# A convolutional-attention block on one core: rolled image loop, two more lead steps and a new order of the mixed stage

## The chip, the cores and the metric

The kernel runs on one core of a Trainium2 chip, which has five engines with instruction streams of their own: TensorE (PE, matmuls into PSUM), VectorE (DVE), ScalarE (ACT), GpSimd (POOL) and SyncE (SP, which here issues transfers). They meet through semaphores alone. The metric is the device time of one launch in microseconds, the median of the runs.

## The reference, cut to what matters

Eight images of 32 x 32 positions with 96 channels go through three residual steps. The shapes are B = 8, T = 1024 positions, C = 96, 6 heads of 16, 4 experts with 384 hidden units, of which the two with the highest probability count.

```python
def _L0_conv_ref(x, qkv_w, qkv_b, proj_w, proj_b, rel_pos_h, rel_pos_w):
    ...
    attn = jnp.einsum('bqd,bkd->bqk', q * SCALE, k)
    rel_h = jnp.einsum('bhwc,hkc->bhwk', r_q, Rh)
    rel_w = jnp.einsum('bhwc,wkc->bhwk', r_q, Rw)
    attn = attn.reshape(b * NH, h, w, h, w) + rel_h[:, :, :, :, None] + rel_w[:, :, :, None, :]
    ...
    attn = jax.nn.softmax(attn, axis=-1)
    out = jnp.einsum('bqk,bkd->bqd', attn, v)
    ...
x = x + _L0_conv_ref(_gn(x), ...)          # attention with relative positions
t = t + _L1_attn_ref(_ln_t(t), ...)        # causal attention
t = t + _L1_ffn_ref(_ln_t(t), ...)         # 4 experts, GELU, the best two weighted
```

## The kernel before, in words

Images pass through a software pipeline. One turn of it (image `it`) is: `attention(it, 1)`, the causal attention of image it; `attention(it, 0)`, the first attention of the next image; `norm`; and `mix(it)`, in which the experts of image it run together with the projection, the normalisation, the q, k and v of the second layer and the first row maxima of the next image. The turns are `None` (the prologue's image), 0, 1 to 5, 6 and 7. `kind_of` (L169) names them first, second, body, pre and last. Each engine has its own function for each stage and runs them in the same sequence.

**Attention.** A score tile of 128 keys by 1024 queries is made in `psT` (two slots), ScalarE's exp takes it to `probs`, and matmuls with the values add up in `psOM`. The exponent needs a row maximum beforehand: TensorE also makes all scores the other way round in `psS` (two banks, `max_scores`, L591), VectorE reduces each (L1279), and the negated maxima reach an operand row by a small transfer. These maximum steps for the next pair of heads are spread between the score tiles. In the causal attention, `LEAD` of them are done ahead of the first score tile (in `attention`, TensorE's part, with `skip` for those already done); the rest of the pair's 24 steps is spread.

**The mixed stage.** Its order stands in a table, `MIX`, as words that each engine reads from left to right; each engine does what concerns it of a word. The words that matter:
- u0 to u11: `up`, TensorE makes the hidden tile in a slot of `psT` (L755), ScalarE's Gelu takes it (L1063)
- d0 to d11: `down`, TensorE's product with w2 in `psS` (L769); after every third, ScalarE's `expert_out` (L1071)
- b0 to b3: `back`, TensorE transposes an expert's output into `psOM` (L787), and VectorE's eight operations add it, weighted, to x2 (L1390, `expert_add`)
- R0 to R3: `rel`, the relative-position products in `psOM` (L564, L566). Rn needs `rel_free` from all L before it, R3 thus from L5
- H0 to H7 and L0 to L7: two for each R. H (`rel_high`, L1046 and L1047) is ScalarE's copy of the leading part out of `psOM`; L (`rel_low`, L1408) is VectorE's subtraction that yields the rest. b0 needs all of them, since it writes `psOM`
- V0, V1: `val`, the values of the second layer (L550, stored by ScalarE at L940)
- m0 to m15: `max`, the first pair's scores in `psT` (L800, L803), reduced by VectorE (L1381)
- tmax: the transpose of these maxima (L850), after which the next causal attention begins

A psT slot is free again when the fill two before has been taken. SyncE's `slots1` reloads `qr` for the next layer once R3 has read it; m0 waits for that transfer.

Images 1 to 5 are written out as plain Python loops, so all instructions stand one after another in each engine's stream, and each wait compares a semaphore with a constant that `upto` computes (L196).

Of the kernel before, what the change touches and what calls it, by code (L numbers as in the profile page):

```python
# [13 lines left out]
B, HS, WS, C = 8, 32, 32, 96  # L14
# [34 lines left out]


STAGES = ("p_gn", "p_qkv0", "gn", "attn1", "p_rel", "lead", "turn", "last_turn", "attn0", "qkv0", "attn0b", "norm", "mix")
LEAD = 6
QKV_AT = 2 * NT + 2


# [17 lines left out]
def seq(text):  # L73

    names = {"u": "up", "d": "down", "b": "back", "m": "max", "R": "rel", "H": "rhi", "L": "rlo", "v": "val0", "V": "val", "q": "qk"}
    return [(names.get(w.rstrip("0123456789"), w.rstrip("0123456789")), int(w.lstrip("abcdefghijklmnopqrstuvwxyzRHLV") or 0))
            for w in text.split()]


MIX = seq("gate gates u0 u1 R0 d0 H0 L0 H1 L1 v0 u2 d1 v1 ln den R1 u3 d2 u4 H2 L2 u5 res H3 d3 nrm L3 u6 d4 d5 tr R2 H4 L4 q0 q1 lev V0 "  # L80
          "d6 V1 H5 L5 u7 u8 R3 d7 H6 L6 H7 L7 u9 b0 d8 b1 u10 m0 m1 m2 m3 d9 m4 m5 m6 u11 m7 m8 m9 d10 m10 m11 b2 d11 m12 m13 m14 m15 b3 tmax")


def there(stage, kind):

    if stage in ("p_gn", "p_qkv0", "p_rel"):
        return kind == "first"
    if stage == "last_turn":
        return kind == "last"
    if stage in ("gn", "qkv0", "rel"):  # L90
        return kind in ("first", "second", "body")
    if stage in ("attn1", "turn", "norm", "a"):
        return kind != "first"
    return kind != "last"


def parts(kind):

    return [p for p in ("rel", "a", "next_mix") if there(p, kind)]


def part_of(what):

    return "a" if what[0] in ("up", "down", "back", "gate", "gates") else "rel" if what[0] in ("rel", "rhi", "rlo", "val0") else "next_mix"


def steps(stage, kind):
    return [x for x in MIX if part_of(x) in parts(kind)]

# [59 lines left out]
def kind_of(it):  # L169

    if it is None:
        return "first"
    return "body" if not isinstance(it, int) else {0: "second", B - 2: "pre", B - 1: "last"}.get(it, "body")


def incs(sem, stage, kind):

    table = INCS[sem]
    if stage == "mix":
        return sum(table.get(p, 0) for p in parts(kind))  # L180
    return table.get(stage, 0) if there(stage, kind) else 0
# [14 lines left out]
def upto(sem, it, stage, n):  # L196


    kind = kind_of(it)
    here = START + before(sem, stage, kind) + n  # L200
    if it is None:
        return here
    here += total(sem, "first")
    if kind == "second":
        return here
    if kind == "last":
        return here + total(sem, "second") + (B - 3) * PER[sem] + total(sem, "pre")
    return it * PER[sem] + (total(sem, "second") - PER[sem] + here)
# [12 lines left out]
def next_layer0(it):  # L221

    return kind_of(it) in ("first", "second", "body")
# [21 lines left out]
def build(nc, x_tok, x_t, consts, hots, masks, w_qkv0, b_qkv0, w_p0, b_p0, rel_h, rel_w, w_qkv1, w_p1, gate_w, gate_b,  # L245
          w1, b1, w2, b2, out):
    with ExitStack() as ctx:
# [46 lines left out]
        dve_chain = sems["dve_chain"]  # L294
# [101 lines left out]
        def _(sp):  # L396
# [68 lines left out]
            def attention1(it):  # L465

                if next_layer0(it):
                    load_x(it + 2)
                for p in range(PAIRS):
                    gather(it, 1, p)  # L470

            def attention0(it, row):

                sp.wait_ge(t_free, upto("t_free", it, "attn0", 0))
                sp.dma_start(x0[:, :, :], x_tok[row]).then_inc(x0_in, 16)
                gather(it, 0, 0)
                if next_layer0(it):
                    spill_levels(it, "qkv0")
                gather(it, 0, 1)
                if next_layer0(it):  # L480
                    spill_wide(it, "qkv0")
                    operands0(slice(0, 4))
                gather(it, 0, 2)
                if next_layer0(it):
                    operands0(slice(4, NH))
                slots1(it)

            def store(it, row):

                sp.wait_ge(y_free, upto("y_free", it, "mix", NE))  # L490
                sp.dma_start(out[row], x2[:, :, :]).then_inc(out_done, 16)
# [8 lines left out]
            attention1(0)  # L500
            attention0(0, 1)
            store(0, 0)
            for it in range(1, B - 2):
                attention1(it)
                attention0(it, it + 1)
                store(it, it)
# [10 lines left out]
        def _(pe):  # L517
# [86 lines left out]
            def attention(it, layer):  # L604
# [46 lines left out]
                if layer == 1:  # L651
                    pe.wait_ge(l1_in, upto("l1_in", it, "attn1", 0))
                    for fill in range(LEAD):
                        max_scores(it, st, fill)
                for p in range(PAIRS):

                    next_q = layer == 0 and p == 1 and next_layer0(it)
                    skip = LEAD if layer == 1 and p == 0 else 0
                    ahead = [(st, f) for f in range(p * n + skip, (p + 1) * n)] if p + 1 < PAIRS else []
# [228 lines left out]
            attention(0, 1)  # L888
            attention(0, 0)
            mix(0)  # L890
            for it in range(1, B - 2):
                attention(it, 1)
                attention(it, 0)
                mix(it)
# [20 lines left out]
        def _(act):  # L915
# [208 lines left out]
            attention(0, 1)  # L1124
            attention(0, 0)
            mix(0)
            for it in range(1, B - 2):
                attention(it, 1)
                attention(it, 0)
                mix(it)  # L1130
# [9 lines left out]
        @block.gpsimd  # L1140
        def _(pool):
            def level3(it, stage):
                for s in range(1 if stage == "mix" else 2):
                    pool.wait_ge(lvl2, upto("lvl2", it, stage, s + 1))
                    nc.gpsimd.tensor_tensor(split[:, s, 2, :], res_of[s][0:C, :], split[:, s, 1, :],  # L1145
                                            ALU.subtract).then_inc(lvl3, 1)

            def den(it):

                g = nc.gpsimd  # L1150
                pool.wait_ge(il0, upto("il0", it, "turn", 1))
                g.tensor_tensor(lb[:, :], lb[:, :], il[:, :], ALU.mult).then_inc(pool_chain, 1)
                pool.wait_ge(pool_chain, upto("pool_chain", it, "turn", 1))
                g.tensor_tensor(lb[:, :], lb[:, :], il[:, :], ALU.mult).then_inc(pool_chain, 1)
                g.tensor_tensor(att[0:C, :], il[:, :], il[:, :], ALU.add).then_inc(pool_chain, 1)
                pool.wait_ge(pool_chain, upto("pool_chain", it, "turn", 3))
                g.tensor_tensor(il[:, :], att[0:C, :], lb[:, :], ALU.subtract).then_inc(pool_chain, 1)
                pool.wait_ge(pool_chain, upto("pool_chain", it, "turn", 4))
                g.tensor_tensor(att[0:C, :], il[:, :], au[:, :], ALU.mult).then_inc(att_ready, 1)

            for ones in (xg[C:C + 1, :], xnt[C:C + 1, :], xf[C:C + 1, :], att[C:C + 1, :], kr[C:C + 1, :, :],
                         kb[C:C + 1, :, :].bitcast(F32)):
                nc.gpsimd.memset(ones, 1.0).then_inc(ones_set, 1)
            level3(None, "p_qkv0")
            level3(None, "qkv0")
            level3(None, "mix")
            den(0)
            level3(0, "qkv0")
            level3(0, "mix")
            for it in range(1, B - 2):  # L1170
                den(it)
                level3(it, "qkv0")
                level3(it, "mix")
            den(B - 2)
            level3(B - 2, "mix")
# [3 lines left out]
        def _(dve):  # L1179
# [34 lines left out]
            count = {}  # L1214

            def link(it, stage, ins):

                key = (it, stage)
                count[key] = count.get(key, 0) + 1
                ins.then_inc(dve_chain, 1)  # L1220
                dve.wait_ge(dve_chain, upto("dve_chain", it, stage, count[key]))
# [231 lines left out]
            def attention0(it):  # L1453
                per = PER_PAIR[0]
                if next_layer0(it):
                    ahead = per + per * 5 // (5 * (NT - 2))
                    maxima(it, "attn0", range(ahead))
                    for s in range(2):
                        residual(it, "qkv0", 0, s)
                    maxima(it, "attn0", range(ahead, 2 * per))  # L1460
                else:
                    maxima(it, "attn0", range(2 * per))
# [16 lines left out]
            attention0(0)  # L1479
            norm(0)  # L1480
            mix(0)
            for it in range(1, B - 2):
                attention1(it)
                attention0(it)
                norm(it)
                mix(it)
# [5 lines left out]
            den(B - 1, "last_turn")  # L1492
            norm(B - 1)
            mix(B - 1)
            for (it, stage), n in count.items():
                assert incs("dve_chain", stage, kind_of(it)) == n, (stage, it, n)


# [63 lines left out]
```

## Time and profile before

| | before |
|---|---|
| median of 3 runs | 2108.4 us (2106.8 to 2109.1) |
| the profiled execution | 2109.1 us |
| its span | 2107.2 us |
| mean granted TensorE clock | 0.942 |
| TensorE busy | 1847.2 us, 88% |
| VectorE busy | 1248.2 us, 59% |
| ScalarE busy | 1119.8 us, 53% |
| GpSimd busy | 144.7 us, 7% |
| transfers | 110.98 MB, mean 53 GB/s |

In a table of stretches each row has the stretch in us from the span's start, its length, and the busy time (with the number of instructions) of PE, PEld (weight loads), DVE, ACT and POOL, then the granted TensorE clock as a share of full speed, the share of the DMA engines, and GB/s. A timeline row has its start and length in us, the engine, the line, the operation, what it writes and reads, and how many instructions are merged in it. The busy share is an average over stages. A row of the timeline or of a table of stretches belongs to one stage; the column in brackets at a row's end tells how long its engine had been idle just before and what ended that.

### The profile page before, as it was taken

To read this page: it belongs to the slowest core of one execution; us is meant where nothing else is said; L and a number is where in the kernel's file an instruction comes from. 1 tells how busy PE (TensorE), PEld (TensorE's weight loads), DVE (VectorE), ACT (ScalarE), POOL (GpSimd) and SP (SyncE) were. 2 spreads that over 40 slices of the span, in tenths; PEclk is the share of its full clock that TensorE was granted. 3 is DMA by queue.
4 is the path that set the end of the run, shared out by engine and by line. 5 is a ranking of instruction groups with operands and counts; after the bars stand their busy time and mean duration, and the time that the engine had idled before them with its cause. 6 is when DMAs were issued, how large, how long until landed. Compare 5 with 4: busy or idle time off the path is not lost.

```text
span 2107.2 us, 25342 instructions
## 1 busy us (share of the span) xinstructions
PE 1847.2 (88%) x9408; PEld 742.6 (35%) x9408; DVE 1248.2 (59%) x2508; ACT 1119.8 (53%) x1423; POOL 144.7 (7%) x69
## 2 busy tenths in 40 slices
PE   2697589998899988998899988999889988999858
PEld 1132233343234433343333432344333433334323
DVE  5671676546764667636765467636676466744631
ACT  2256345674456744675456744567345745555433
POOL 3000002000020000200020000200002000200000
PEclk7599599999999999999999999999999999999979
DMA  6416400354016320263003440163202630002100
GB/s 139 58 35 110 75 12 19 86 66 83 11 30 116 68 39 18 51 101 68 21 19 86 66 83 11 30 116 70 37 19 51 101 68 15 17 11 59 27 11 8
DMA packets 55699, 110.98 MB, mean 53 GB/s; under 512 B 17686, under 2 KB 18903, under 8 KB 54040
## 3 DMA queue, kind: packets, MB, share of 16 engines
q1 hardware_dynamic: 54040, 109.06, 27.5%
q8 instruction: 75, 1.23, 0.3%
q10 hardware_dynamic: 1536, 0.30, 0.1%
q14 instruction: 48, 0.39, 0.1%
HBM read 61.82 MB, written 34.60 MB: 46 GB/s over the span
## 4 chain that ended last, share of the span: by engine, by line
PE 68%; DVE 18%; ACT 5%; DMA 4%; issue 3%; SPq 1%; POOL 1%; ACTq 0%; DVEq 0%; POOLq 0%
PE psOM L645 16%; PE psS L591 12%; PE psT L620 8%; DVE mx L1279 8%; PE psT L621 7%; PE psT L755 6%; PE psS L769 4%; PE psT L623 4%; DVE mrow L1381 3%; PE psT L541 3%; DVE qb L1408 2%; DVE x L1390 1%; PE psT L550 1%; DMA qr<-negb 1%; PE psT L800 1%
## 5 line engine op out<-in xcount | busy, mean ns | idle before, releaser
L1006 ACT ACTIVATE probs<-psT 128x1024 f32<-128x1024 f32 (+7 forms) x768 | 622.7, 837 | 524.3 <-PE psT L621 258.2
L1279 DVE TENSOR_REDUCE mx<-psS 128x1 f32<-128x512 f32 (+3 forms) x1152 | 704.9, 643 | 286.2 <-PE psS L591 217.2
L621 PE MATMUL psT<-qb,kb 97*128 97x512 f32 x768 | 415.6, 585 | 0.0
L645 PE MATMUL psOM<-probs,v 128*32 128x512 f32 (+3 forms) x2688 | 383.3, 558 | 11.6 <-ACT probs L1006 11.6
L591 PE MATMUL psS<-ka,qa 128*128 128x512 bf16 x768 | 298.8, 400 | 38.9 <-DVE mx L1279 19.8
L620 PE MATMUL psT<-qa,ka 128*128 128x512 bf16 x768 | 296.8, 386 | 11.8 <-DVE resid L1268 5.1
L755 PE MATMUL psT<-xf,w1s 97*128 97x512 f32 x384 | 187.8, 623 | 2.1 <-DVE mrow L1381 1.8
L623 PE MATMUL psT<-qr,kr 97*128 97x512 bf16 (+3 forms) x576 | 184.2, 349 | 4.3 <-DMA qr<-negb 3.3
L1408 DVE TENSOR_TENSOR qb<-psOM,qa 32x768 fp32r<-32x768 f32 x128 | 121.8, 952 | 101.6 <-ACT qa L1046 99.7
L769 PE MATMUL psS<-probs,w2s 128*96 128x512 f32 x384 | 180.7, 596 | 0.8 <-ACT att L1071 0.8
L591 PEld LDWEIGHTS psS<-ka,qa 128*128 128x128 bf16 x768 | 71.5, 97 | 308.8 <-DVE mx L1279 244.3
L621 PEld LDWEIGHTS psT<-qb,kb 97*128 97x128 f32 x768 | 151.0, 197 | 44.5 <-issue 1.1
L1063 ACT ACTIVATE probs<-psT 128x1024 f32<-128x1024 f32 x96 | 98.2, 1023 | 116.7 <-PE psT L755 116.0
L591 PE MATMUL psS<-kr,qr 96*128 96x512 bf16 (+3 forms) x384 | 134.8, 361 | 24.9 <-DVE mx L1279 20.8
L620 PEld LDWEIGHTS psT<-qa,ka 128*128 128x128 bf16 x768 | 76.2, 99 | 145.1 <-issue 85.2
L1381 DVE TENSOR_REDUCE mrow<-psT 128x1 f32<-128x128 f32 (+7 forms) x128 | 91.4, 753 | 46.8 <-PE psT L803 45.7
L645 PEld LDWEIGHTS psOM<-probs,v 128*32 128x32 f32 x2688 | 67.6, 108 | 125.9 <-issue 85.2
L755 PEld LDWEIGHTS psT<-xf,w1s 97*128 97x128 f32 x384 | 72.0, 196 | 85.0 <-issue 74.6
L1145 POOL TENSOR_TENSOR split<-resid,split 96x1024 bf16<-96x1024 f32 x16 | 34.1, 2130 | 947.5 <-ACT split L954 947.5
L1390 DVE SCALAR_TENSOR_TENSOR x<-psOM,g,x 128x96 f32<-128x96 f32 x256 | 60.4, 308 | 60.4 <-PE psOM L787 60.4
L769 PEld LDWEIGHTS psS<-probs,w2s 128*96 128x96 f32 x384 | 58.2, 163 | 81.7 <-issue 73.0
L591 PEld LDWEIGHTS psS<-kr,qr 96*128 96x128 bf16 x384 | 38.6, 102 | 132.8 <-DVE mx L1279 120.4
(146 smaller groups left out, 1651.3 us busy)
## 6 DMA issues: line engine op xcount, KB each, us to landing
scr<-split SPq DMA_DIRECT2D x32, 576.0 KB, 4.4
scr<-qb SPq DMA_DIRECT2D x16, 768.0 KB, 6.8
qr<-scr SPq DMA_DIRECT2D x48, 192.0 KB, 6.5
au<-ot SPq DMA_DIRECT2D x192, 32.0 KB, 2.0
lb<-ot SPq DMA_DIRECT2D x192, 32.0 KB, 2.0
qr<-scr SPq DMA_DIRECT2D x48, 128.0 KB, 4.4
kr<-scr SPq DMA_DIRECT2D x48, 128.0 KB, 7.3
qa<-scr SPq DMA_DIRECT2D x32, 128.0 KB, 3.7
```

The source lines that it names most:

```text
L591: last = mm(bank[:, 0:n], q[0:rows, h, t * P:(t + 1) * P], k[0:rows, h, kc * HALF:kc * HALF + n], start=True, stop=not diagonal)
L620: mm(o[:, a:b], ka[:, h, ks], qa[:, h, a:b], start=True, stop=False)
L621: last = mm(o[:, a:b], kb[:, h, ks], qb[:, h, a:b], start=False, stop=True)
L623: last = mm(o[:, a:b], kr[:, h, ks], qr[:, h, a:b], start=True, stop=a != q0)
L645: last = mm(psO[j:j + 2 * HD, a - c * HALF:HALF], v[:, kt, 2 * p + hh, :], probs[:, (2 * kt + hh) % 4, a:(c + 1) * HALF], start=kt == 0, s ...
L755: last = mm(o[:, c * HALF:(c + 1) * HALF], w1s[:, a:a + P], xf[:, c * HALF:(c + 1) * HALF], start=True, stop=True)
L769: last = mm(psS[0:C, c, :], w2s[:, n, :], hbuf[:, n % 4, c * HALF:(c + 1) * HALF], start=j == 0, stop=j == HJ - 1)
L1006: A(probs[:, n % 4, q0:T], psT[:, t_slot(ts, m), q0:T], ACT.Exp).then_inc(t_free, 1)
L1063: A(hbuf[:, n % 4, :], psT[:, t_slot(stage, fill), :], ACT.Gelu).then_inc(ta_free, 1)
L1279: V.reduce_max(mx[layer][:, p % 2, (h % 2) * NT + t, kc:kc + 1], psS[:, s_bank(st, fill), 0:max_cols(layer, t, kc)], AX).then_inc(s_free, 1)
L1381: V.reduce_max(mrow[:, 0, n:n + 1], psT[:, t_slot(st, fill), 0:cols], AX).then_inc(t_free, 1)
L1408: ins = V.tensor_tensor(rest[0], rest[1], lead[0], ALU.subtract)
```

## The change

Three things are changed. The Python loops over images 1 to 5 become hardware loops, one on each engine, with a compare and a jump back at the end; the image number is then a register, so each wait in the loop compares a semaphore with a register that an extra instruction has set. `LEAD` is 8 instead of 6. And the `MIX` table is in another order in two places.

```diff
-LEAD = 6
+LEAD = 8
...
-MIX = seq("gate gates u0 u1 R0 d0 H0 L0 H1 L1 v0 u2 d1 v1 ln den R1 u3 d2 u4 H2 L2 u5 res H3 d3 nrm L3 u6 d4 d5 tr R2 H4 L4 q0 q1 lev V0 "
-          "d6 V1 H5 L5 u7 u8 R3 d7 H6 L6 H7 L7 u9 b0 d8 b1 u10 m0 m1 m2 m3 d9 m4 m5 m6 u11 m7 m8 m9 d10 m10 m11 b2 d11 m12 m13 m14 m15 b3 tmax")
+MIX = seq("gate gates u0 u1 R0 d0 H0 L0 H1 L1 v0 u2 d1 v1 ln den R1 u3 d2 u4 H2 L2 u5 res H3 d3 nrm L3 u6 d4 d5 tr R2 H4 L4 q0 q1 lev V0 d6 V1 "
+          "u7 H5 L5 R3 u8 d7 H6 L6 H7 L7 u9 b0 d8 u10 b1 m0 m1 m2 m3 d9 m4 m5 m6 "
+          "u11 m7 m8 m9 m10 d10 m11 m12 b2 m13 m14 d11 m15 b3 tmax")
...
-            for it in range(1, B - 2):
+            with pe.Fori(1, B - 2) as it:
                 attention(it, 1)
                 attention(it, 0)
                 mix(it)
```

The other four engines' loops change in the same way. `kind_of` now takes any image number other than 0 and 6 as the last one, and a register as a body; VectorE's count of chained operations is kept by kind instead of by image.

TensorE's stream in the mix of images 1 to 5, from V1 to the second b. L755 is u, L564 and L566 are R, L769 is d and L787 is b. Before:

```order
L550 MATMUL psT<-wqkv,xnt 128x96 x4
L755 MATMUL psT<-xf,w1s 128x512 x4
L564 MATMUL psOM<-qr,relt 32x192
L566 MATMUL psOM<-qr,relt 32x192
...
L769 MATMUL psS<-probs,w2s 96x512 x2
L755 MATMUL psT<-xf,w1s 128x512 x2
L787 MATMUL psOM<-cst,xg 128x96 x8
L769 MATMUL psS<-probs,w2s 96x512 x2
L787 MATMUL psOM<-cst,att 128x96 x8
L755 MATMUL psT<-xf,w1s 128x512 x2
```

The same place of the change, up to d7 (its line numbers are one higher):

```order
L551 MATMUL psT<-wqkv,xnt 128x96 x4
L533 REGISTER_ALU
L756 MATMUL psT<-xf,w1s 128x512 x2
L578 REGISTER_ALU
L565 MATMUL psOM<-qr,relt 32x192
L567 MATMUL psOM<-qr,relt 32x192
...
L533 REGISTER_ALU
L756 MATMUL psT<-xf,w1s 128x512 x2
L768 REGISTER_ALU
L770 MATMUL psS<-probs,w2s 96x512 x2
```

Only u7 is left between V1 and R3; u8 stands behind R3, and most waits have a register step ahead of them.

ScalarE's stream in the same place, from the stores of V0 and V1. L1063 is the Gelu of a u, L1046 with L1047 an H. Before:

```order
L940 ACTIVATE v<-psT 128x24x16 x2
L1046 ACTIVATE qa<-psOM 32x4x6x32
L1047 ACTIVATE qa<-psOM 32x192x4
L1063 ACTIVATE probs<-psT 128x1024 x2
L1046 ACTIVATE qa<-psOM 32x4x6x32
L1047 ACTIVATE qa<-psOM 32x192x4
```

Of the change, from the store of V1:

```order
L941 ACTIVATE v<-psT 128x24x16
L1062 REGISTER_ALU
L1063 REGISTER_ALU
L1064 ACTIVATE probs<-psT 128x1024
L1045 REGISTER_ALU
L1047 ACTIVATE qa<-psOM 32x4x6x32
L1048 ACTIVATE qa<-psOM 32x192x4
L1062 REGISTER_ALU
L1063 REGISTER_ALU
L1064 ACTIVATE probs<-psT 128x1024
```

H5 stood ahead of both Gelus and now stands between them. The next H (H6) follows the Gelu of u8 in both.

## Rows read from the trace of the kernel before

**Rows 1.** Stretches: the turn of image 3, and the end of its mix
```profile
1002.20:1247.80 245.60, 226.68 (x1176) 91.10 (x1176) 152.91 (x311) 140.23 (x178) 17.68 (x8) 0.98 0.30 55
1223.00:1247.80 24.80, 19.71 (x96) 9.29 (x96) 16.99 (x41) 4.78 (x6) 0.00 (x0) 1.00 0.52 74
```

**Rows 2.** Timeline, TensorE, image 2's mix: start, length, line, idle before
```profile
967.43 3.62 PE L755 MATMUL psT<-xf,w1s 97*128 97x512 f32 x8
970.99 0.26 PE L564 MATMUL psOM<-qr,relt 96*32 96x192 bf16 x1
...
972.40 1.96 PE L769 MATMUL psS<-probs,w2s 128*96 128x512 f32 x4
...
977.34 0.85 PE L787 MATMUL psOM<-cst,xg 96*128 96x96 f32 x8 [1.26 <-DVE qb L1408]
...
980.27 0.85 PE L787 MATMUL psOM<-cst,att 96*128 96x96 f32 x8 [0.36 <-DVE x L1390]
980.96 1.91 PE L755 MATMUL psT<-xf,w1s 97*128 97x512 f32 x4
```

**Rows 3.** Timeline, ScalarE and VectorE, the same place
```profile
967.63 0.49 ACT L940 ACTIVATE v<-psT 128x384 f32<-128x384 f32 x1 [0.71 <-PE psT L550]
968.15 0.80 ACT L1046 ACTIVATE qa<-psOM 32x768 bf16<-32x768 f32 x1
968.98 1.93 DVE L1408 TENSOR_TENSOR qb<-psOM,qa 32x768 fp32r<-32x768 f32 x2 [0.54 <-ACT qa L1046]
...
971.15 1.02 ACT L1063 ACTIVATE probs<-psT 128x1024 f32<-128x1024 f32 x1 [0.33 <-PE psT L755]
...
972.50 0.80 ACT L1046 ACTIVATE qa<-psOM 32x768 bf16<-32x768 f32 x1 [0.32 <-PE psOM L566]
973.33 3.86 DVE L1408 TENSOR_TENSOR qb<-psOM,qa 32x768 fp32r<-32x768 f32 x4 [2.42 <-ACT qa L1046]
```

**Rows 4.** Timeline, from the second expert addition to tmax
```profile
981.16 1.89 DVE L1390 SCALAR_TENSOR_TENSOR x<-psOM,g,x 128x96 f32<-128x96 f32 x8 [1.04 <-PE psOM L787]
983.09 0.29 DVE L1381 TENSOR_REDUCE mrow<-psT 128x1 f32<-128x128 f32 x1
...
996.42 1.88 DVE L1390 SCALAR_TENSOR_TENSOR x<-psOM,g,x 128x96 f32<-128x96 f32 x8
...
998.34 3.81 DVE L1381 TENSOR_REDUCE mrow<-psT 128x1 f32<-128x640 f32 x4
...
1002.21 0.28 PE L850 MATMUL psT<-cst,mrow 128*16 128x128 f32 x1 [0.80 <-DVE mrow L1381]
```

**Rows 5.** Stretches around falls of the granted clock, and a timeline row
```profile
925.00:929.00 4.00, 4.00 (x7) 1.44 (x5) 2.88 (x13) 2.43 (x3) 0.00 (x0) 0.59 1.03 115
1002.80:1004.20 1.40, 0.00 (x0) 0.00 (x0) 1.40 (x8) 0.82 (x1) 0.00 (x0) 1.00 0.02 3
1004.20:1007.60 3.40, 3.21 (x11) 1.21 (x12) 2.40 (x5) 0.53 (x2) 0.00 (x0) 0.51 0.68 231
...
924.27 5.38 PE L755 MATMUL psT<-xf,w1s 97*128 97x512 f32 x8
```

**Rows 6.** Timeline, the start of image 3's causal attention
```profile
1004.86 2.15 DVE L1279 TENSOR_REDUCE mx<-psS 128x1 f32<-128x384 f32 x4 [0.37 <-PE psS L594]
...
1006.32 0.63 PE L623 MATMUL psT<-qr,kr 97*128 97x512 bf16 x1
...
1007.96 0.69 DVE L1279 TENSOR_REDUCE mx<-psS 128x1 f32<-128x512 f32 x1 [0.95 <-PE psS L591]
```

**Rows 7.** Waits of TensorE in 1002.2 to 1085 us: total, times, longest
```profile
PE psS L591 <- DVE mx L1279: 5.4, 12, 1.4
```

**Rows 8.** The page's instruction queue; the gate's matmuls; the last expert addition
```profile
q8 instruction: 75, 1.23, 0.3%
...
922.46 1.95 PE L745 MATMUL psOM<-gw,xf 97*128 97x4 f32 x16
...
1002.08 1.88 DVE L1390 SCALAR_TENSOR_TENSOR x<-psOM,g,x 128x96 f32<-128x96 f32 x8
```

More of the change, by code:

```diff
@@ L172, in kind_of @@
         return "first"
-    return "body" if not isinstance(it, int) else {0: "second", B - 2: "pre", B - 1: "last"}.get(it, "body")
+    return "body" if not isinstance(it, int) else {0: "second", B - 2: "pre"}.get(it, "last")
 def incs(sem, stage, kind):
@@ L502, in _ @@
             store(0, 0)
-            for it in range(1, B - 2):
+            with sp.Fori(1, B - 2) as it:
                 attention1(it)
@@ L890, in _ @@
             mix(0)
-            for it in range(1, B - 2):
+            with pe.Fori(1, B - 2) as it:
                 attention(it, 1)
@@ L1126, in _ @@
             mix(0)
-            for it in range(1, B - 2):
+            with act.Fori(1, B - 2) as it:
                 attention(it, 1)
@@ L1169, in _ @@
             level3(0, "mix")
-            for it in range(1, B - 2):
+            with pool.Fori(1, B - 2) as it:
                 den(it)
@@ L1216, in link @@
             def link(it, stage, ins):
-                key = (it, stage)
+                key = (kind_of(it), stage)
                 count[key] = count.get(key, 0) + 1
@@ L1481, in _ @@
             mix(0)
-            for it in range(1, B - 2):
+            with dve.Fori(1, B - 2) as it:
                 attention1(it)
@@ L1494, in _ @@
             mix(B - 1)
-            for (it, stage), n in count.items():
-                assert incs("dve_chain", stage, kind_of(it)) == n, (stage, it, n)
+            for (kind, stage), n in count.items():
+                assert incs("dve_chain", stage, kind) == n, (stage, kind, n)
 def _constants(np):
```

## The prediction

> **What bounds the kernel now.** I read the table of stretches first. One image takes 245.6 us and TensorE is busy in 226.7 of them, so anything that leaves TensorE without work on the path to the next image costs its full length; only in the last 24.8 us of an image is it clearly less loaded (19.7 us), with VectorE at 17.0 us [rows 1]. The period repeats from image to image, so what is read from image 2 (922 to 1002 us) stands for the others. Next I followed the chain of waits and the timeline through the mix of that image. From 967.4 us they run together: TensorE issues u7 and u8, eight matmuls in 3.62 us, then R3, then d7 and u9, and meets b0 only at 977.34 us, after an idle 1.26 us for which VectorE's last qb subtraction is named [rows 2]. On the other engines H5 and L5 run while TensorE works on u7 and u8, so that L5 ends at 970.91 us (968.98 + 1.93) and R3 starts 0.08 us later with no pause; then H6, L6, H7, L7 lead to b0 [rows 2, 3]. So R3, H6/L6/H7/L7 and b0 are on the path already, and what hides H5 and L5 is the matmul time of u8. From b0 to tmax (24.87 us) the path changes between TensorE, ScalarE and VectorE: reductions of psT, the expert additions, and d and u work [rows 4].
>
> **H5 behind u7, u8 behind R3.** The two moves act on one chain, so I replay it with the durations of the rows. V1 is stored at 968.12 us (967.63 + 0.49) [rows 3]. H5 started right then; now the gelu of u7 is ahead of it in ScalarE's order. u7 ends on TensorE at 967.43 + 1.81 (half of 3.62) = 969.24 us; a gelu starts 0.10 us behind its matmuls (u8: 967.43 + 3.62 = 971.05, gelu at 971.15) and takes 1.02, so 969.34 to 970.36 us. H5 starts at 970.38. L5 starts 0.83 us behind H5's start (968.15 to 968.98) and takes 1.93, so it ends at 973.14 us [rows 2, 3]. R3 needs L5, and nothing now stands between u7 and R3 on TensorE: R3 starts at 973.22 us, and TensorE waits 4.0 us (969.24 to 973.22) where it did not wait. R3 lasts 1.41 us (970.99 to 972.40), to 974.63. Now u8: to 976.44. Its gelu, ahead of H6 on ScalarE as before, ends at 976.54 + 1.02 = 977.56 us, so H6 starts at 977.58 us where it started at 972.50 [rows 3]. L6 and L7 follow 0.83 us later and take 3.86 us, to 982.27 us; b0 follows 0.15 us later (977.19 to 977.34) at 982.42 us: **+5.1 us**. TensorE's d7 and u9 (about 3.7 us) end at about 980.1, so it waits again, 2.3 us. Queued behind the waiting R3 are u8, d7, u9 and b0; SyncE's reload of qr for the next layer also waits for R3 and moves by 2.2 us, but m0, which needs it, moves by more. This happens in the mixes that hold both expert work and R3: images 0 to 5, six times: 6 x 5.1 = **30.5 us**. Bounds: nothing if all of it is absorbed later (a rival below), 7 us each if H6 also meets a busy ScalarE.
>
> **The end of the mix.** u10 now goes ahead of b1. b1 used to wait 0.36 us for the first expert addition [rows 2]; u10 now covers that, but b1 ends 4.99 us behind b0 instead of 3.62, and the second addition (1.89 us) ends at b0 + 7.1 instead of b0 + 5.7, so that m0 is reduced 1.4 us later. TensorE has run ahead by then, so m1 to m3 follow one another on VectorE without the waits of before, and at d9 about 0.35 us of the loss is left. At the very end d10, b2 and d11 are each pushed behind reductions. VectorE then has m11, m12, the third addition, m13, m14 and m15 in a row from about b0 + 18.7 (m10 reduced as before, d10's 1.75 us, then m11's matmuls): 0.69 us for 512 columns [rows 6], 1.88 for the addition, 3.81 for the four wider ones [rows 4], 6.4 us together, so tmax comes at b0 + 25.2 against b0 + 24.87 before. That is **+0.3 us**, in the seven mixes with expert and next-layer work: 2.1 us. Bounds: -1.4 us (the d9 pieces overlap better than I let them) to +1.5 us (b1's delay is kept).
>
> **TensorE's clock.** The granted clock was 0.59 in 925 to 929 us, and eight u matmuls there took 5.38 us where they take 3.62 us at full clock: +1.76 us for one such stretch. The other drop of an image came behind 1.40 us without a matmul (1002.8 to 1004.2): then 0.51 for the next 3.4 us [rows 1, 5]. Those are pauses shorter than the new one of 4.0 us, so I expect that R3 and u8, both on the chain, run at the lower level (1.2 GHz) for one stretch: +1.7 us; part of another behind the second pause: +0.3 us. 6 x 2.0 = **12 us**. Bounds: 0 (it stays at 2.4 GHz) to 3 x 1.7 = 5.1 us each.
>
> **Eight lead steps instead of six.** Each first attention (eight of them) starts with these score tiles, through two banks that VectorE empties. The sixth was followed by the first scores at 1006.32 us; VectorE's four reductions 1004.86 to 1007.01 set when a seventh (0.63 us at that clock) and an eighth can go [rows 6]. The seventh starts at about 1006.8, the eighth at 1007.1, the scores at 1007.55: 1.2 us later, of which about 0.8 us is TensorE work that is then missing from later, where it is full: +0.4 us, 8 x 0.4 = **3.2 us**. From the other side, TensorE waits 5.4 us for these reductions in one first attention, twelve times [rows 7]; two more done early may save one or two waits of 0.45 us. Bounds: -0.9 to +1.2 us each.
>
> **The loop.** Images 1 to 5 are now one loop on each engine: four jumps back. The profile of before has no such jump. The nearest row is the instruction queue: 75 packets took 0.3% of 16 engines' 2107 us, 1.35 us each [rows 8]. If a jump waits for one, TensorE's is at tmax, right ahead of the lead steps; VectorE is then busy until 1003.96 with the last addition, which covers 1.5 us [rows 8]. Between 0 and 3 us, I take 1.0: 4 us. ScalarE's and SyncE's jumps fall in their own waits. By the Trainium skill (Runtime: NRT & Kernel Launch, Instruction fetch mechanics) a taken branch whose target is outside the two pages held must wait for a fetch; at the packet's duration that would be 4 x 1.35 = 5.4 us, and no run so far shows it.
>
> Inside the loop nearly each wait compares with a register, which an added register step computes first: 313 built into TensorE's stream, nearly all in the loop. The trace has no such step. Nearest: 16 matmuls of 4 columns with their 16 weight loads in 1.95 us, 61 ns an instruction [rows 8]. Bounds: 0, and 313 x 61 ns = 19.1 us an image, 95 us for five. The long matmuls of attention (0.39 to 0.6 us) let the sequencer prepare ahead, but VectorE's chains of 0.2 us operations and waits that come last do not hide it: I take 1.5 us an image, near the lower end, 7.5 us. By the Trainium skill (Advanced Engine Details and Errata, Engine Queue Depths) TensorE queues 64 instructions, ScalarE and VectorE 8; by that rule the matmul stream hides its steps and only the short chains pay. No row shows the depth.
>
> **Sum**, on the profiled execution's own 2109.1 us (span 2107.2 and 1.9 around it): 30.5 + 2.1 + 12 + 3.2 + 4 + 7.5 = 59.3, so 2168.4. The median of the runs is 0.7 lower: **2168 us**.
>
> **Rivals.** (A) *The register steps are not hidden.* For it: ScalarE and VectorE wait for TensorE and back some hundred times an image, and each step then stands in the handover. Against: TensorE is mostly the late one. Full price: 2168 + 95 - 7.5 = 2256 us. (B) *The pause is absorbed.* The last 24.8 us of an image have 5.1 us of idle TensorE [rows 1]; if work pushed behind R3 fits there without moving tmax, the 30.5 us go: 2168 - 30.5 - 12 = 2126 us. Against: b0 is what starts that stretch, and it moves. (C) *The new tail runs VectorE without gaps.* Place: b0 to tmax. It has 17.0 us of VectorE work in 24.8 us, so up to 7.8 us an image, 7 x 7.8 = 54.6 us; with a fuller TensorE the clock stays up too: 2109 + 30.5 + 3.2 + 11.5 - 54.6 = 2100 us, faster than before. It decides from 45.2 / 7 = 6.5 us an image. Against: u9, u10, u11 and d9 to d11 must pass TensorE in between, and the order at the end puts additions behind more reductions, not fewer. (D) *The first move does not bite*, because H5's gate is elsewhere: then only the tail, the lead and the loop remain, 2126 us, as in B.
>
> **Chances.** Forecast with its own spread (2140 to 2200) 0.65; A in part or whole (above 2200) 0.14; B or D 0.15; C 0.03; small net changes 0.03. Range 2126 to 2222. Faster by over 0.2% (4 us, about what a measurement of this kernel can tell from none) 0.04, within it 0.03, slower 0.93.
>
> **What would show it.** In the changed profile R3's first matmul has about 4 us of idle TensorE before it, named for VectorE's qb; H6 starts about 8.3 us behind the end of u7; b0 waits about 2.3 us; the granted clock drops between R3 and d7; the time from b0 to tmax is 25 to 25.5 us; an image is some 9 to 11 us longer, in image 0 (outside the loop) 8 to 9. If image 0 is as long as before, the chain is wrong; if images 1 to 5 are over 15 us longer than image 0 in the same stretches, A is right.

## The result: 2172.8 us against 2108.8, and the profile after

The changed kernel takes 2172.8 us in the median of four runs (2166.7 to 2178.9), the kernel before 2108.8: ratio 1.0298, 95% interval 1.0276 to 1.0319, 64 us slower (58 to 67 by the interval). The forecast was 2168 us in a range of 2126 to 2222. The profiled execution took 2174.6 us, with a span of 2172.8.

| | before | after |
|---|---|---|
| span of the profiled execution | 2107.2 us | 2172.8 us |
| mean granted clock | 0.942 | 0.929 |
| TensorE busy | 1847.2 us, 88% | 1873.2 us, 86% |
| VectorE busy | 1248.2 us | 1246.8 us |
| ScalarE busy | 1119.8 us | 1121.3 us |
| image 3, tmax to tmax | 245.6 us | 255.7 us |

The other engines are busy about as long as before. TensorE is busy 26 us longer with as many matmuls, at a lower mean clock; the remaining 40 us are idle time. From tmax to tmax, image 0 (ahead of the loop) is 11.5 us longer than before, and images 1 to 5 are 7.0, 13.5, 10.1, 13.6 and 12.4 us longer; part of that spread is where the low-clock stretches fall, since images 1 to 5 differ by up to 3.1 us among themselves before the change too. The stretches of image 3 after, to be held against [rows 1] (columns as there):

```profile
1030.90:1286.60 255.70, 229.80 (x1177) 91.88 (x1177) 152.85 (x312) 140.28 (x178) 17.70 (x8) 0.97 0.28 54
1261.00:1286.60 25.60, 19.85 (x97) 9.46 (x97) 17.76 (x43) 5.55 (x7) 0.00 (x0) 1.00 0.38 48
```

The place at which the chain was to break is the mix of image 2 after, in the timeline of TensorE, ScalarE and VectorE (line numbers one higher; L756 is u, L1064 its Gelu, L1047 and L1048 an H, L1409 an L, L565 and L567 R3). It answers to [rows 2, 3]:

```profile
989.47 1.91 PE L756 MATMUL psT<-xf,w1s 97*128 97x512 f32 x4
989.67 0.49 ACT L941 ACTIVATE v<-psT 128x384 f32<-128x384 f32 x1 [0.62 <-PE psT L551]
991.42 1.02 ACT L1064 ACTIVATE probs<-psT 128x1024 f32<-128x1024 f32 x1 [1.25 <-PE psT L756]
992.47 0.80 ACT L1047 ACTIVATE qa<-psOM 32x768 bf16<-32x768 f32 x1
993.30 1.92 DVE L1409 TENSOR_TENSOR qb<-psOM,qa 32x768 fp32r<-32x768 f32 x2 [2.74 <-ACT qa L1047]
995.28 0.26 PE L565 MATMUL psOM<-qr,relt 96*32 96x192 bf16 x1 [3.90 <-DVE qb L1409]
...
996.68 3.78 PE L756 MATMUL psT<-xf,w1s 97*128 97x512 f32 x4
1000.50 1.02 ACT L1064 ACTIVATE probs<-psT 128x1024 f32<-128x1024 f32 x1 [6.40 <-PE psT L756]
1001.55 0.80 ACT L1047 ACTIVATE qa<-psOM 32x768 bf16<-32x768 f32 x1
```

R3 waits 3.90 us for VectorE's qb; before there was no wait. R3 itself takes as long as before (1.40 us), but u8 then takes 3.78 us where four such matmuls took 1.91 just ahead. The granted clock is at the lower level there (second row; the first is the pause):

```profile
991.40:995.00 3.60, 0.00 (x0) 0.00 (x0) 1.68 (x2) 2.63 (x3) 0.00 (x0) 1.00 0.75 246
995.20:1002.00 6.80, 6.72 (x23) 2.64 (x24) 0.03 (x1) 1.48 (x2) 0.00 (x0) 0.52 0.35 87
```

H6 starts at 1001.55, 12.1 us behind u7's start; before it was 5.1 us (967.43 to 972.50). The second new place is the jump back of the loop, between tmax and the lead steps, here at the end of image 2's mix (L851 tmax, L592 a lead step, L927 ScalarE's table load):

```profile
1030.67 1.89 DVE L1391 SCALAR_TENSOR_TENSOR x<-psOM,g,x 128x96 f32<-128x96 f32 x8
1030.89 0.27 PE L851 MATMUL psT<-cst,mrow 128*16 128x128 f32 x1 [0.79 <-DVE mrow L1382]
...
1034.94 1.28 ACT L927 ACT_TABLE_LOAD   x1 [3.47 <-issue]
1035.13 0.28 PE L592 MATMUL psS<-kr,qr 96*128 96x128 bf16 x1 [3.97 <-issue]
```

Before, the first lead step stood 0.1 us behind tmax and VectorE's addition filled the time [rows 8]. Now "issue" (nothing that the profile shows) holds TensorE 3.97 us and ScalarE 3.47 us. Before, the granted clock was low here for 6.8 us (1004.2 to 1011.0). Now it is low for about 10 us, from inside the pause on, and TensorE works about 8 us of them; the first of these:

```profile
1035.20:1042.00 6.80, 6.25 (x23) 2.39 (x24) 4.57 (x9) 2.18 (x3) 0.00 (x0) 0.50 0.13 47
```

### The profile page after: what moved, and what is told of

Its sections match the earlier page's. It is cut to its first block, busy times and chain, and to the rows that moved or that the text cites. A ratio compares the mean times of both kernels' runs of the same rounds, so it can differ in the third digit from the quotient of the medians.

```text
span 2172.8 us, 29007 instructions
## 1 busy us (share of the span) xinstructions
PE 1873.2 (86%) x9408; PEld 750.1 (35%) x9408; DVE 1246.8 (57%) x2508; ACT 1121.3 (52%) x1423; POOL 145.3 (7%) x69
## 4 chain that ended last, share of the span: by engine, by line
PE 67%; DVE 15%; issue 6%; ACT 5%; DMA 4%; SPq 1%; POOL 1%; DVEq 0%; ACTq 0%; POOLq 0%
PE psOM L646 15%; PE psS L592 12%; PE psT L621 8%; PE psT L622 7%; DVE mx L1280 6%; PE psT L756 6%; PE psS L770 5%; PE psT L624 3%; DVE mrow L1382 2%; PE psT L542 2%; DVE qb L1409 2%; DVE x L1391 1%; DMA qr<-negb 1%; PE psT L551 1%; PE psOM L567 1%
## 5 line engine op out<-in xcount | busy, mean ns | idle before, releaser
L592 PE MATMUL psS<-ka,qa 128*128 128x512 bf16 x768 | 300.9, 401 | 37.6 <-DVE mx L1280 18.8
L1409 DVE TENSOR_TENSOR qb<-psOM,qa 32x768 fp32r<-32x768 f32 x128 | 121.8, 952 | 139.7 <-ACT qa L1047 137.9
L756 PE MATMUL psT<-xf,w1s 97*128 97x512 f32 x384 | 198.4, 650 | 1.8 <-DVE mrow L1382 1.8
L770 PE MATMUL psS<-probs,w2s 128*96 128x512 f32 x384 | 189.8, 622 | 0.8 <-ACT att L1072 0.8
L1064 ACT ACTIVATE probs<-psT 128x1024 f32<-128x1024 f32 x96 | 98.4, 1025 | 158.9 <-PE psT L756 158.3
L592 PEld LDWEIGHTS psS<-ka,qa 128*128 128x128 bf16 x768 | 71.8, 98 | 311.8 <-DVE mx L1280 262.5
L592 PE MATMUL psS<-kr,qr 96*128 96x512 bf16 (+3 forms) x384 | 136.6, 368 | 38.2 <-issue 16.8
L756 PEld LDWEIGHTS psT<-xf,w1s 97*128 97x128 f32 x384 | 75.4, 206 | 94.4 <-issue 84.5
L592 PEld LDWEIGHTS psS<-kr,qr 96*128 96x128 bf16 x384 | 37.9, 100 | 152.2 <-DVE mx L1280 119.7
```

The lines of the kernel that those rows point to most:

```text
L592: last = mm(bank[:, 0:n], q[0:rows, h, t * P:(t + 1) * P], k[0:rows, h, kc * HALF:kc * HALF + n], start=True, stop=not diagonal)
L756: last = mm(o[:, c * HALF:(c + 1) * HALF], w1s[:, a:a + P], xf[:, c * HALF:(c + 1) * HALF], start=True, stop=True)
L770: last = mm(psS[0:C, c, :], w2s[:, n, :], hbuf[:, n % 4, c * HALF:(c + 1) * HALF], start=j == 0, stop=j == HJ - 1)
L1064: A(hbuf[:, n % 4, :], psT[:, t_slot(stage, fill), :], ACT.Gelu).then_inc(ta_free, 1)
L1409: ins = V.tensor_tensor(rest[0], rest[1], lead[0], ALU.subtract)
```

## The experiments

All start from the kernel before, so that each gain or loss reads against 2107 to 2110 us, the kernel before on the same chip in the same session.

**1. The loops alone.**

```diff
-            for it in range(1, B - 2):
+            with pe.Fori(1, B - 2) as it:      # and so on the other four engines
```

> The kernel before with the hardware loops alone. Theory (the price sits at the jump back): the profile of the change shows TensorE idle about 3.9 us at each of the four jumps and a longer low-clock stretch behind it; image 2 to 5 reach the first residual matmuls 5 to 6.8 us later, of which about 1 us is the larger LEAD. So four times 4.5 to 5.5 us, 18 to 22 us, plus up to 0.5 us of register steps in each of five images: 2127 to 2134 us, with turn 1 (in the loop, no jump before it) as long as before within 0.7 us. Rival (the register steps cost, spread over the image): turns 1 to 5 all grow alike, by about 4 us, and the pause at the jump is short without the other edits. My prediction had 11.5 us: 2120 us.

Measured: 2125.6 us, ratio 1.0077 (1.0060 to 1.0094), +16 us. The waits at the jump into image 3, total, times, longest:

```profile
PEld psS L591 <- issue: 4.0, 1, 4.0
ACT negb L979 <- PE psT L850: 3.9, 1, 3.9
PE psS L591 <- issue: 3.9, 1, 3.9
ACT L926 <- issue: 3.7, 1, 3.7
```

The same pause as in the full change, so it does not need the new order. From tmax to tmax, image 1 takes 247.6 us (no jump ahead of it), images 2 to 5 take 248.4, 250.2, 249.1 and 250.2. Image 1 comes close to its length before (247.2). The time is just below the 2127 to 2134 us expected, though the interval (13 to 20 us) doesn't exclude 18. A part of the pause is won back at once: the first lead step of images 2 to 5 comes 3.8 to 4.0 us later than before, the first score tile only 2.8 to 3.0 us (in image 2, 7.03 us behind tmax instead of 4.12).

**2. LEAD 8 alone.**

```diff
-LEAD = 6
+LEAD = 8
```

> The kernel before with LEAD 8 alone. Theory (two more handshakes with VectorE ahead of the first score tile, and nothing gained later): the first score tile comes 0.9 to 1.2 us later and about 0.9 us of it is still there at the first residual matmul: 8 x 0.9 = 7 us, 2116 us. Rival (it only moves work, as my prediction had it): +0.4 us each, 2112 us. Second rival (VectorE's head start saves waits): no change or below 2108 us.

Measured: 2115.2 us, ratio 1.0026 (1.0013 to 1.0038), +5.7 us, with 0.4 us each (3.2 us) inside the interval and 0.9 (7 us) too. The first score tile comes 5.37 us behind tmax in image 2 instead of 4.12, and part of that comes back: at the first residual matmul 0.3 us of it is left in image 2, and 0.8 us in images 1 and 3. In images 4 and 5 over 2 us stand there, and both (with image 0) have a low-clock stretch some 41 us behind tmax that the kernel before hasn't; in image 4:

```profile
1284.40:1287.90 3.50, 2.98 (x11) 0.59 (x12) 1.79 (x4) 0.00 (x0) 0.00 (x0) 0.51 0.00 0
```

What brings these stretches is not shown.

**3. The first reordering alone.**

```diff
-... V0 d6 V1 H5 L5 u7 u8 R3 d7 H6 ...
+... V0 d6 V1 u7 H5 L5 R3 u8 d7 H6 ...
```

> The kernel before with the first reordering alone (u7 ahead of H5, R3 ahead of u8). Theory (the chain gelu u7 - H5 - L5 - R3 - u8 - gelu u8 - H6): R3 waits 3.9 to 4.0 us in images 0 to 5, b0 comes 6.5 to 7.1 us later than before counted from u7, of that 5.1 us chain and the rest the low clock behind the pause: 6 x 5.1 to 7.1 = 31 to 43 us, 2140 to 2151 us. Rival (the pause is absorbed before tmax or lies only with the loop): under 2120 us.

Measured: 2154.4 us, ratio 1.0214 (1.0196 to 1.0231), +45 us: the largest part of the change, and slightly above what I gave. The timeline of image 2's mix: the pause, the slow u8 and what b0 still waits.

```profile
985.58 0.34 PE L563 MATMUL psOM<-qr,relt 96*32 96x192 bf16 x1 [3.96 <-DVE qb L1407]
...
987.02 3.78 PE L754 MATMUL psT<-xf,w1s 97*128 97x512 f32 x4
...
996.78 0.85 PE L786 MATMUL psOM<-cst,xg 96*128 96x96 f32 x8 [1.70 <-DVE qb L1407]
```

u7 starts at 979.71, so b0 stands 17.1 us behind it where it was 9.9 us (977.34 - 967.43): +7.1 us, against 5.1 for the chain and 2.0 for the clock in the prediction. b0 to tmax is 24.87 us in five of the six images, as before (26.0 in image 5, where a low-clock stretch falls into it): nothing is absorbed.

**4. The second reordering alone.**

```diff
-... b0 d8 b1 u10 m0 ... m9 d10 m10 m11 b2 d11 m12 m13 m14 m15 b3 tmax
+... b0 d8 u10 b1 m0 ... m9 m10 d10 m11 m12 b2 m13 m14 d11 m15 b3 tmax
```

> The kernel before with the second reordering alone (u10 ahead of b1; d10, b2 and d11 later). Theory from the profile of the change: where the clock stays up b0 to tmax takes 24.5 to 24.6 us instead of 24.87, so -0.3 us in seven images: 2106.5 us, a gain at the edge of what can be told. My prediction had +0.3 us an image, 2111 us. Rival (the later d10 and d11 leave TensorE thin and the clock falls): +1.3 to 2.5 us in several images, 2112 to 2125 us.

Measured: 2107.1 us, ratio 0.9987 (0.9972 to 1.0001), -2.4 us and not told apart from nothing. The profile does show b0 to tmax as 24.46 to 24.49 us in every image, against 24.87 before. VectorE's timeline in image 2, where b0 starts at 973.01 us: m7 and m8, then m11 to the last addition.

```profile
987.30 1.42 DVE L1380 TENSOR_REDUCE mrow<-psT 128x1 f32<-128x1024 f32 x2 [1.57 <-PE psT L802]
...
991.23 1.42 DVE L1380 TENSOR_REDUCE mrow<-psT 128x1 f32<-128x512 f32 x2 [1.39 <-PE psT L802]
992.57 1.88 DVE L1389 SCALAR_TENSOR_TENSOR x<-psOM,g,x 128x96 f32<-128x96 f32 x8
994.37 3.07 DVE L1380 TENSOR_REDUCE mrow<-psT 128x1 f32<-128x768 f32 x3
997.36 0.76 DVE L1389 SCALAR_TENSOR_TENSOR x<-psOM,g,x 128x96 f32<-128x96 f32 x3
```

m7 is reduced at b0 + 14.3 us, as before, m11 at b0 + 18.2, and from there VectorE needs 6.1 us to the start of its last addition.

**5. H5 behind u7 only.**

```diff
-... V1 H5 L5 u7 u8 R3 d7 ...
+... V1 u7 H5 L5 u8 R3 d7 ...
```

> The kernel before with H5 and L5 behind u7 only (u7, u8, R3 stay in a row on TensorE). Theory (one chain): H5 waits for the Gelu of u7, L5 ends at about 973.1 us on image 2's scale, u8 covers 1.8 us of it, so R3 waits 2.2 us and b0 comes 2.2 us later: 6 x 2.2 = 13 us, plus 0 to 1.7 us of low clock in each: 2121 to 2132 us. Rival (u8 covers it): same as before within 4 us.

Measured: 2123.5 us, ratio 1.0070 (1.0048 to 1.0092), +13.6 us. b0 stands 12.2 us behind u7 in four images (+2.3) and 13.2 in images 0 and 5, where the mean granted clock between the two was 0.74.

**6. R3 ahead of u8 only.**

```diff
-... V1 H5 L5 u7 u8 R3 d7 ...
+... V1 H5 L5 u7 R3 u8 d7 ...
```

> The kernel before with R3 ahead of u8 only (H5, L5 stay ahead of u7). Theory: L5 ends at 970.91 us and R3, ready to go at 969.24, waits 1.7 us; u8 then runs behind R3 and its Gelu delays H6, which starts at 975.4 us instead of 972.5: b0 +2.9 us, 6 x 2.9 = 17 us, little low clock since the pause is short: 2126 to 2132 us. Together with the H5 run this gives the 5.1 us of the chain. Rival (R3 alone carries the loss, H6 does not wait for u8's Gelu): +1.5 us each or less, 2118 us.

Measured: 2131.2 us, ratio 1.0098 (1.0078 to 1.0118), +21 us. R3 starts as late as before and b0 stands 13.9 us behind u7, +4.0, of which 2.9 was the chain. The rest is the clock: behind a pause of 1.6 us it was low for one stretch from 977.8 us on in image 2 as well, in the middle of u8, which took 3.0 us instead of 1.9.

```profile
977.01 3.01 PE L754 MATMUL psT<-xf,w1s 97*128 97x512 f32 x4
...
977.80:981.20 3.40, 3.40 (x5) 1.19 (x4) 0.00 (x0) 1.06 (x2) 0.00 (x0) 0.50 0.54 128
```

So each half of the move costs by itself. Together the two runs cost 35 us and the whole move 45, each of the three uncertain by about 4 us. In b0's delay the halves give 2.3 + 4.0 = 6.3 us an image and the whole 7.1: the low clock takes 1.1 us of u8 in run 6 and 1.9 us in run 3.

**7. and 8. The loop on TensorE alone, and on the other four alone.**

```diff
-            for it in range(1, B - 2):
+            with pe.Fori(1, B - 2) as it:      # run 7: only here; run 8: sp, act, pool, dve only
```

> The kernel before with the hardware loop on TensorE alone; the other four engines stay written out. Theory (TensorE's own jump ahead of the lead steps is the price): the same 16 us as with all loops, 2122 to 2127 us, pause of 3.7 to 3.9 us at each jump. Rival (ScalarE's or VectorE's jump ends last): most of the loss is gone, under 2114 us.

> The kernel before with hardware loops on the other four engines and TensorE written out. Theory: VectorE's jump is covered by the last expert addition but for about 1 us, ScalarE's by the wait for the first score tile but for 0 to 2 us (in the run with all loops its table load began 3.5 us late): 0 to 6 us, 2109 to 2115 us. Rival (each engine's jump costs what TensorE's does): 2120 us or more.

Measured: TensorE's loop alone 2124.0 us, ratio 1.0062 (1.0040 to 1.0084), +13 us; the other four 2110.1 us, ratio 1.0009 (0.9997 to 1.0021), at most 4.4 us. At a jump of the second kernel, ScalarE still stands still for 3.5 us. But when its table load is over it waits another 0.6 us for TensorE's first score tile (third line), so nothing of that pause reaches the first exp:

```profile
ACT L926 <- issue: 3.5, 1, 3.5
PE psS L591 <- DVE mx L1279: 2.0, 1, 2.0
...
ACT probs L1006 <- PE psT L623: 0.6, 1, 0.6
...
DVE mx L1279 <- issue: 0.5, 1, 0.5
```

What does reach it is VectorE's jump: its first reduction starts 0.5 us late, TensorE waits 2.0 us for it instead of 1.4 (second and last line), and the first score tile comes 4.72 us behind tmax instead of 4.11. TensorE's jump is the one on the path.

**9. Two images a turn.** Images 1 to 4 in two turns, image 5 written out: one jump.

```diff
-            for it in range(1, B - 2):
-                attention(it, 1)
-                ...
+            with pe.Fori(0, 2) as turn:
+                for it in (turn * 2 + 1, turn * 2 + 2):
+                    attention(it, 1)
+                    ...
+            for it in (B - 3,):
+                attention(it, 1)
+                ...
```

> Hardware loops on all engines, but two images a turn: images 1 to 4 in two turns, image 5 written out behind. One jump instead of four. Theory (4.0 us for each jump, register steps almost free): +4 us, 2113 to 2115 us. Rival (what costs is being in the loop, in four of the five images as before): +13 us, 2122 us.

Measured: 2113.9 us against 2107.4, ratio 1.0037 (1.0021 to 1.0053): 7.8 us, interval 4.4 to 11.2. The median lies in the 2113 to 2115 us of the theory; its 4.0 us lies just outside the interval, the rival's 13 us outside it too. The only pause is the one at the jump into image 3:

```profile
PE psS L596 <- issue: 3.5, 1, 3.5
```

With J for a jump and R for an image in the loop, run 1 gives 4J + 5R = 16.1 and this run J + 4R = 7.8, so J = 2.3 and R = 1.4 us, with 95% bounds of about 2 us either way for J and 1.3 us for R. Within this profile, image 3 takes 248.3 us and the other three in the loop 246.0, 246.4 and 246.7. The first score tile behind a jump comes 2.5 to 3.2 us later than before (runs 1, 7 and 9), so the jump is worth some 2 to 4 us. About 1.4 us an image may go with being in the loop; which of its steps costs that was not isolated. None of it lies between u7 and tmax: in run 1 these take 9.81 + 24.95 us in images 1 to 5, against 9.91 + 24.87 before.

**10. and 11. LEAD 4, alone and with the second reordering.**

```diff
-LEAD = 6
+LEAD = 4
```

> The kernel before with LEAD 4. Theory (each pair of lead steps delays the first score tile by about 1 us and only that): the negated maxima have landed by then (issued 1002.82, 1.7 us median to landing), so the first score tile comes 0.5 to 0.9 us earlier, 8 x 0.4 to 0.8: 2103 to 2106 us. Rival (the steps left over crowd the first pair, where VectorE then is late): same or slower, 2108 to 2114 us.

> The kernel before with the second reordering and LEAD 4 together. Theory: the two act at different places and add up, -2.5 us of the reordering and -3 to -6 us of the lead: 2100 to 2104 us, below both kernels. Rival (the tail ends on VectorE and the lead steps wait for it anyway): as the reordering alone, 2107 us.

Measured: 2109.1 us, ratio 1.0007 (0.9990 to 1.0024), and 2105.6 us, ratio 0.9993 (0.9983 to 1.0003). LEAD 4 has its first score tile 2.6 to 2.9 us behind tmax instead of 4.1, and at the first residual matmul (144.2 us behind tmax in image 2, against 144.1) nothing of that is left. For LEAD 4 alone the theory's 2103 to 2106 us was missed and the rival's 2108 to 2114 holds; for the two together, 2105.6 us lies between the theory (2100 to 2104) and the rival (2107). Neither is shown to be faster than the kernel before, so no version here beats both.

**12. d7 in the pause.**

```diff
-... V1 u7 H5 L5 R3 u8 d7 ...       # as in run 3
+... V1 u7 H5 L5 d7 R3 u8 ...
```

> The first reordering, with d7 put into the pause ahead of R3 (u7 H5 L5 d7 R3 u8). Its Gelu is done about 1.1 us behind u7, so TensorE works 1.8 of the 4.0 us, and the chain gelu u7 - H5 - L5 - R3 - u8 - gelu u8 - H6 is unchanged. Theory (the reordering alone cost 45 us, 31 of it the chain of 5.1 us and 10 to 14 the low clock behind the pause): the clock stays up at R3 and u8 and b0 comes 5.1 us later than before: 6 x 5.1 = 31 us, 2137 to 2144 us. Rival (two pauses of 1.1 us lower the clock all the same, or the chain itself is worth 7 us): as the reordering alone, 2150 to 2156 us.

Measured: 2156.4 us, ratio 1.0227 (1.0199 to 1.0256), +48 us. My number was missed. The profile tells why most of it stayed; first the timeline of image 2's mix (L768 is d7, L754 u8 and u9, L786 b0).

```profile
980.95 1.96 PE L768 MATMUL psS<-probs,w2s 128*96 128x512 f32 x4 [1.17 <-ACT probs L1062]
...
983.73 0.26 PE L563 MATMUL psOM<-qr,relt 96*32 96x192 bf16 x1 [0.83 <-DVE qb L1407]
...
985.15 3.70 PE L754 MATMUL psT<-xf,w1s 97*128 97x512 f32 x8
...
993.12 1.51 PE L786 MATMUL psOM<-cst,xg 96*128 96x96 f32 x8 [4.27 <-DVE qb L1407]
994.42 3.50 PE L768 MATMUL psS<-probs,w2s 128*96 128x512 f32 x4
```

The three stretches are R3 with u8 and u9, the wait ahead of b0, and what follows it:

```profile
983.70:988.80 5.10, 5.07 (x24) 1.97 (x24) 0.00 (x0) 1.55 (x2) 0.00 (x0) 1.00 0.26 72
988.90:993.10 4.20, 0.00 (x0) 0.01 (x1) 3.81 (x4) 3.60 (x5) 0.00 (x0) 0.73 0.61 161
993.10:998.40 5.30, 5.28 (x20) 3.05 (x21) 1.89 (x8) 1.12 (x2) 0.00 (x0) 0.57 1.09 139
```

The first half went as said: the clock stays at 1.00 through R3 and u8, and b0 stands 15.3 us behind u7, +5.3, the bare chain. But d7 is now missing where it filled the time ahead of b0. The wait there grows from 1.70 to 4.27 us, the clock falls within it (0.73 over the wait), and behind it d8 takes 3.50 us instead of 1.88: b0 to tmax is 26.6 instead of 24.87 us in images 1 to 5 and 26.0 in image 0. In all 7.0 us an image, as without the filler. The pause was moved, not removed, and the low clock moved with it. The mixes of images 6 and 7, which have no R3, pay for the filler itself: d7 waits 1.17 us for its Gelu there too, and b0 stands 8.3 us behind u7 instead of 6.9.

## Why the prediction was right, and where it was not

The terms of the sum beside what each part costs alone:

| term | predicted | measured alone (95%) |
|---|---|---|
| first reordering, chain and clock | 30.5 + 12 = 42.5 us | +45 (41 to 49) |
| second reordering | +2.1 | -2.4 (-5.9 to +0.2) |
| LEAD 8 | +3.2 | +5.7 (2.7 to 8.0) |
| loops | 4 + 7.5 = 11.5 | +16 (13 to 20) |
| sum | 59.3 | 64 |
| the whole change | | +64 (58 to 67) |

The parts add up to the whole, within the 8 us or so by which sum and whole are uncertain, so no larger overlap between them is left. That the forecast came within 5 us owes something to luck: LEAD, the loops and the first move cost 2.5, 4.5 and 2.5 us more than given, and the end of the mix 4.5 us less.

- *The chain through H5, L5, R3, u8 and H6.* R3 waits 3.90 us (4.0 given), b0 comes 5.3 us late where the clock stays up (run 12; 5.1 given). H5's half is 2.3 us (run 5; 2.2 given); u8's half is 4.0 us, of which 1.1 us is u8 at the low clock (run 6; 2.9 given without the clock). H6 starts 10.2 us behind the end of u7, which is the 8.3 us given and u8's 1.9 us at the low clock, and b0 waits 0.9 to 2.6 us (2.3 given). The replay worked since every duration in it was a row of the same engine doing the same thing, and the chain had no slack [rows 2, 3].
- *The clock.* 2.0 us an image given, 1.8 in run 3 (7.1 less run 12's 5.3). It is not R3 and u8 together, as given: u8 alone takes 1.9 us longer, and R3 1.44 us instead of 1.41. Run 12 shows that the price goes with the longest pause of the mix: the low level came with the 3.96 us ahead of R3 in run 3 and with the 4.27 us ahead of b0 in run 12. A shorter pause does not rule it out: run 6 has a stretch of half the length behind 1.6 us.
- *The end of the mix.* This step missed: given +0.3 us, the trace of run 4 has -0.38 us. I had carried 0.35 us of the late b1 through to d9, and at m7 nothing is left of it; m11 came at b0 + 18.2 and not 18.7; and VectorE's row of six took 6.1 us and not 6.4. In the full change the place varies: 24.6 us in images 2, 3 and 5, but 26.2 and 26.3 in images 1 and 4 and 27.4 in image 0, which have low-clock stretches in it (mean granted clock 0.93, 0.94 and 0.88 from b0 to tmax, against 1.00 in the others). The 25 to 25.5 us given fit none of them.
- *LEAD 8.* The 1.2 us of delay for the first score tile was right (1.25 in run 2), the share that stays was given as 0.4 us; 5.7 / 8 = 0.7 was measured, with 0.4 within the interval. Low-clock stretches that the sum did not have are a part of it (run 2).
- *The loop.* The sum of 11.5 us was too small (13 to 20 measured), and the jump is the term that is clearly mis-sized. I took 1.0 us for a jump, since I expected VectorE's addition to cover one packet of 1.35 us. The pause is 3.4 to 5.1 us and TensorE's low level there lasts longer: 2 to 4 us a jump. For the register steps 1.5 us an image was given; all that belongs to the loop other than the jump came out at 1.4, anywhere from 0.1 to 2.7, so this term is neither confirmed nor refuted. Rival A (19 us an image on TensorE) is ruled out: all loops together cost 16 us.
- *Rivals B, C and D.* Nothing is absorbed (run 3: b0 to tmax unchanged at 24.87), the new tail gains 0.4 us and not 7.8, and the first move does bite. An image was to be 9 to 11 us longer and image 0 8 to 9; images 1 to 5 are 11.3 us longer in the mean (7.0 to 13.6) and image 0 is 11.5.

What the pause at the jump is: the trace has instruction packets there. In 1031 to 1035.2 us of the changed profile (queue: packets, MB, share of 16 engines)

```profile
q14 instruction: 3, 0.02, 2.4%
q8 instruction: 1, 0.02, 1.5%
```

while the kernel before has none in 1002.2 to 1006.4 us, and image 1, which enters the loop without a jump, shows no pause (its first lead step stands 0.3 us behind tmax). The runs with a loop on some engines tell the queues apart. The first row is a jump of run 7, TensorE's alone (1000.5 to 1004.3 us), the second one of run 8, the other four (997.9 to 1001.9 us):

```profile
q8 instruction: 1, 0.02, 1.6%
...
q14 instruction: 3, 0.02, 2.1%
```

So the one large packet (16 KiB, q8) goes with TensorE's jump. At all thirteen jumps of TensorE in the change and in runs 1, 7 and 9 such a packet starts 0.9 to 1.7 us behind tmax and takes 0.9 to 1.4 us, and the first lead step comes 1.6 to 1.8 us behind its end. The one pause of 5.1 us has a second, of 2.4 us, and there too the lead step comes 1.7 us behind the end of it. That fits the rule of the Trainium skill (Runtime: NRT & Kernel Launch, Instruction fetch mechanics) that a taken branch out of the two pages held must wait for a fetch; the prediction had priced the packet and left out the time ahead of it and behind it. That the fetch is the cause stays argued: no run had a jump without a fetch.

## What to carry to other kernels

Moving one step in a hand-written order can be priced by replaying the chain behind it with the trace's own durations, on every engine that reads the order: two moves of one place each cost 45 us together here, since one put a ScalarE step behind a matmul and the other put a matmul behind the result of that step. A filler for a pause has to come from work that nothing later needs as a filler, or the pause only moves, as in run 12. And when an unrolled loop is rolled up, the loop of the engine on the path is the price (13 us of 16 here), its jump above all, so it pays to put several images in a turn or to keep that one engine's stream written out; the other four engines' loops cost at most 4.4 us together.

## What was not expected of the hardware

- At the jump back, TensorE and ScalarE each stood still for 3.4 us and more, also when only the one or only the other had a loop (runs 7 and 8); four instruction packets fell into that time in the full change, and TensorE went on 1.6 to 1.8 us behind the end of its last one.
- Of the register steps, 313 an image in TensorE's stream and over 200 in ScalarE's and in VectorE's, little is seen: u7 to tmax in the loop is 34.76 us instead of 34.78 (run 1).
- The granted clock was at the lower level behind a pause of 4 us in the middle of full work: 0.52 for 6.8 us behind R3's pause in image 2, and again in images 3 to 5 of the changed kernel. Behind a pause of 1.6 us (run 6) it was there for 3.4 us.
